# Feed-forward: residual by TensorE, second scaling on ScalarE, bias row added to x earlier; three by-query banks

## The diff under test

In the feed-forward, TensorE adds the residual into the bank of the second product (`yT` against the identity); the bias row b2 is added by VectorE as it takes the sum out, and for the last set by TensorE. The second norm's scaling, for sets 0 to 2, is done by ScalarE with scale and offset per node, and VectorE completes it (gain, then x) one slot later. GpSimd adds the bias row `ln2_b_row` to x in place, during attention. In the attention loop by-query scores rotate over banks G, A and B, values are weighed into bank F alone, and the first ten by-query units use other banks and waits.

```diff
-    s1_b, s2_b = (banks["A"], banks["B"]), (banks["C"], banks["D"], banks["E"])
-    o_b, turn_b = (banks["F"], banks["G"]), banks["H"]
+    s2_b, o_b, turn_b = (banks["C"], banks["D"], banks["E"]), banks["F"], banks["H"]
     def query_bank(n):
-        return s2_b[n % 2] if n in (6, 7) else s1_b[n % 2]
+        if n < AHEAD:
+            return banks["ABABEFCDAB"[n]]
+        return banks["GAB"[(n - AHEAD) % 3]]
...
                 pe.wait_ge(att.x_pos_ready, 2 * SETS - STREAMS + n + 1)
-            elif n in (6, 7):
-                pe.wait_ge(proj.low_ready[1], SETS)
+            elif n < 4:
+                pe.wait_ge(top_ready, n - 1)
+            elif n < 8:
+                pe.wait_ge(proj.low_ready[1 if n > 5 else 0], SETS)
+            elif n < AHEAD:
+                pe.wait_ge(top_ready, n - 5)
+            elif n == AHEAD:
+                pe.wait_ge(proj.v_ready, SETS)
             else:
-                pe.wait_ge(top_ready, n - 3 if n in (8, 9) else n - 1)
+                pe.wait_ge(top_ready, n - 2)
...
         def turn_top(m):
             pe.wait_ge(spread_ready, m + 1)
-            if m == 0:
-                pe.wait_ge(proj.low_ready[0], SETS)
-            else:
+            if m > 0:
                 pe.wait_ge(probs_ready, m * UNITS - RING + 1)
...
             if n == 0:
-                pe.wait_ge(cleared, 2)
+                pe.wait_ge(cleared, 1)
                 pe.wait_ge(proj.ones_set, 1)
             if pair == 0:
-                after(pe, oT_ready, go - 1)
+                after(pe, oT_ready, go)
             for j in range(HALF):
                 g, par = block(j)
-                inst = nc.tensor.matmul(o_b[go % 2][32 * j:32 * j + HD + 1, graph(pair)],
+                inst = nc.tensor.matmul(o_b[32 * j:32 * j + HD + 1, graph(pair)],
...
         def clear():
-            dve.wait_ge(proj.low_ready[0], SETS)
-            dve.wait_ge(proj.v_ready, SETS)
-            for b in o_b:
-                nc.vector.memset(b[:], 0.0).then_inc(cleared, 1)
+            dve.wait_ge(top_ready, 6)
+            nc.vector.memset(o_b[:], 0.0).then_inc(cleared, 1)
...
-        def first_norm(f):
-
-            s = f % 2
-            after(pool, residual_ready, f - 1)
-            pool.wait_ge(norm1.z_ready, f + 1)
-            nc.gpsimd.tensor_tensor(by_graph(gained[s][:]), by_graph(norm1.z[s][:]), every_graph(w["ln1_g_row"]),
-                                    ALU.mult).then_inc(gained_done, 1)
-            after(pool, y2_ready, f - 1)
-            pool.wait_ge(gained_done, f + 1)
-            nc.gpsimd.tensor_tensor(by_graph(residual[s][:]), by_graph(gained[s][:]), every_graph(b1b2),
-                                    ALU.add).then_inc(residual_ready, 1)
...
         def lift(f):
-            s = f % 2
-            after(pool, xo_ready, f - 1)
-            nc.gpsimd.tensor_tensor(by_graph(lifted[s][:]), graphs_of(x_sb, f), every_graph(w["ln2_b_row"]),
+            nc.gpsimd.tensor_tensor(graphs_of(x_sb, f), graphs_of(x_sb, f), every_graph(w["ln2_b_row"]),
                                     ALU.add).then_inc(lifted_ready, 1)
         def slot(f):
             if f > 0:
                 second_norm(f - 1)
-            if f < SETS - 1:
-                first_norm(f + 1)
-            lift(f)
             if f < SETS - 2:
                 first_root(f + 2)
...
+                if first or f == SETS - 1:
+                    added = range(G) if first else graphs
+                    for g in added:
+                        nc.tensor.matmul(out_bank(f, g)[:, graph(g)], yT[s][:, graph(g)], w["ident"][:],
+                                         start=g == added[0], stop=False)
                 if f == SETS - 1:
                     cols = slice(graphs[0] * P, (graphs[-1] + 1) * P)
-                    pe.wait_ge(residual_ready, f + 1)
-                    nc.tensor.matmul(out_bank(f, graphs[0])[:, cols], w["ident"][:], residual[s][:, cols],
-                                     start=True, stop=False)
+                    nc.tensor.matmul(by_graph(out_bank(f, graphs[0])[:, cols]), w["ident"][:],
+                                     w["b2_row"][:].unsqueeze(1).broadcast_to([P, G // 2, P]), start=False, stop=False)
                 for b in range(BLOCKS):
                     if half == 0:
                         pe.wait_ge(hid_ready, f * BLOCKS + b + 1)
                     for g in graphs:
                         inst = nc.tensor.matmul(out_bank(f, g)[:, graph(g)], hidden[s][:, b, graph(g)],
-                                                w["Wff2_T"][:, b, :], start=first and b == 0 and g == graphs[0],
+                                                w["Wff2_T"][:, b, :], start=False,
                                                 stop=last and b == BLOCKS - 1 and g == graphs[-1])
...
+        def scale_y2(f):
+            s = f % 2
+            act.wait_ge(offset2_ready, f + 1)
+            for g in range(G):
+                inst = nc.scalar.activation(centred2[s][:, graph(g)], y2[s][:, graph(g)], ACT.Identity,
+                                            scale=rstd2[s][:, g:g + 1], bias=offset2[s][:, g:g + 1])
+            inst.then_inc(scaled2_ready, 1)
         def slot(f):
...
             if f < SETS - 1:
                 take_y(f + 1)
+            if f > 0:
+                scale_y2(f - 1)
...
         def norm_y(f):
-            after(dve, gained_done, f - 1)
+            after(dve, norm1.z_turned, f - 1)
             normalise(nc, dve, norm1, f, y[f % 2])
...
         def second_sum(f):
             dve.wait_ge(ff_mm, 2 * f + 2)
-            dve.wait_ge(residual_ready, f + 1)
-            nc.vector.tensor_tensor(y2[f % 2][:], out_bank(f, 0)[:], residual[f % 2][:], ALU.add).then_inc(y2_ready, 1)
+            after(dve, scaled2_ready, f - 1)
+            nc.vector.tensor_tensor(by_graph(y2[f % 2][:]), by_graph(out_bank(f, 0)[:]), every_graph(w["b2_row"]),
+                                    ALU.add).then_inc(y2_ready, 1)
...
+        def offset(f):
+            s = f % 2
+            dve.wait_ge(rstd2_ready, f + 1)
+            nc.vector.scalar_tensor_tensor(out=offset2[s][:], in0=mv2[s][:, :, 0], scalar=-1.0, in1=rstd2[s][:],
+                                           op0=ALU.mult, op1=ALU.mult).then_inc(offset2_ready, 1)
+
+        def complete(f):
+            s = f % 2
+            dve.wait_ge(scaled2_ready, f + 1)
+            nc.vector.tensor_tensor(by_graph(centred2[s][:]), by_graph(centred2[s][:]), every_graph(w["ln2_g_row"]),
+                                    ALU.mult).then_inc(centred2_done, 1)
+            dve.wait_ge(centred2_done, f + 1)
+            dve.wait_ge(lifted_ready, f + 1)
+            after(dve, stored[s], (f // 2) * 16)
+            nc.vector.tensor_tensor(xo[s][:], centred2[s][:], columns_of(x_sb, f), ALU.add).then_inc(xo_ready, 1)
+
...
                 inst = nc.vector.scalar_tensor_tensor(out=xo[s][:, graph(g)], in0=centred2[s][:, graph(g)],
-                                                      scalar=rstd2[s][:, g:g + 1], in1=lifted[s][:, graph(g)],
+                                                      scalar=rstd2[s][:, g:g + 1], in1=x_sb[:, f * G + g, :],
...
-        def end(e):
-            if ENDS[e][0] < SETS - 1:
-                second_sum(e)
-            second_moments(e)
-            centre(e)
-            finish(e)
-
         def last_ends():
+            complete(SETS - 2)
             for e in range(SETS - 1, len(ENDS)):
-                end(e)
+                second_moments(e)
+                centre(e)
+                finish(e)
         def slot(f):
             if f > 0:
                 halve_y(f)
+            if f > 1:
+                complete(f - 2)
             if f < SETS - 1:
                 norm_y(f + 1)
             if f > 0:
-                end(f - 1)
+                second_sum(f - 1)
+                second_moments(f - 1)
             if f < SETS - 2:
                 begin(f + 2)
+            if f > 0:
+                offset(f - 1)
...
-            f.begin()
+            for slot in range(SETS):
+                f.lift(slot)
             f.first_root(0)
-            f.first_norm(0)
             f.first_root(1)
             for slot in range(SETS):
                 f.slot(slot)
...
             p.values(SETS - 1)
             t.queries(4)
             t.queries(6)
+            t.queries(8)
             p.mask(SETS - 1)
-            t.queries(8)
             t.turn_top(0)
...
-                if n == HEAD + 8:
+                if n == ALL_UNITS:
                     f.turn_y(0)
```

More of the change, by code:

```diff
@@ L1100, in attend @@
     HALF = HEADS // 2
-    UNITS = G * 2
+    UNITS, AHEAD = G * 2, 10
     ALL = SETS * UNITS
@@ L1283, in evacuate @@
             after(act, o_turned, go - 1)
-            nc.scalar.activation(oT[go % 2][:], o_b[go % 2][:], ACT.Copy).then_inc(oT_ready, 1)
+            nc.scalar.activation(oT[go % 2][:], o_b[:], ACT.Copy).then_inc(oT_ready, 1)
         parts = Parts()
@@ L1337, in attend @@
     parts = Parts()
```

(27 more changed lines are left out.)

## The computation

```python
h = jnp.maximum(_layernorm(x), 0.0)              # eps 1e-5
q, k, v = jnp.split(h @ Wqkv.T + bqkv, 3, axis=-1)     # 8 heads of 16
scores = jnp.einsum('bhqd,bhkd->bhqk', q * HEAD_DIM**-0.5, k)
scores = jnp.where(allowed[:, None], scores, -jnp.inf)
ctx = softmax(scores) @ v                        # heads side by side
h1 = _layernorm(h + ctx @ Wo.T + bo) * ln1_g + ln1_b
ff = jax.nn.relu(h1 @ W1.T + b1) @ W2.T + b2     # 512 hidden features
x = x + _layernorm(h1 + ff) * ln2_g + ln2_b
```

## Where the time went without the edit

| what | value |
|---|---|
| median of 3 runs | 269.76 us |
| profiled execution, its own time | 269.84 us |
| its span, slowest core (all cores) | 268.1 us (261.7 to 268.1) |
| busy share of the span: PE, DVE, ACT, POOL | 81%, 75%, 53%, 32% |
| ScalarE hands over `yT` of sets 0 to 3 (end of L1517) | 217.6, 228.8, 237.7, 250.9 us |
| VectorE starts to split it (L1560) | 217.59, 229.10, 242.86, 252.81 us |
| VectorE's last instruction ends | 264.38 us |

### Profiler output for the unedited kernel

One profiled execution on the slowest core, in us unless ns is written; L12 is line 12 of the kernel. 1 busy time (PEld: TensorE's weight loads), 2 busy tenths in 40 slices (PEclk: granted clock), 3 DMA queues, 4 the chain that ended last, 5 costly groups with the idle time before them and its releaser, 6 DMA issues.

```text
span 268.1 us, 6325 instructions; the slowest of 8 cores (261.7 to 268.1 us)
## 1 busy us (share of the span) xinstructions
PE 216.3 (81%) x2484; PEld 140.9 (53%) x2484; DVE 201.2 (75%) x586; ACT 142.0 (53%) x299; POOL 85.4 (32%) x87
## 2 busy tenths in 40 slices
PE   5598988989989586788799976896799959966780
PEld 1344544555435365576665654565567728653670
DVE  1789999998998966878999875446552475899983
ACT  3047565766556638888787662455445524512230
POOL 3202243523587511122113009700000133672641
PEclk9689999999999979999999995569999968997997
DMA  6960000000000000000001312000000000001111
GB/s 131 252 235 1 2 0 0 2 1 2 1 0 0 2 0 0 1 4 1 0 0 46 94 47 56 2 5 2 5 2 6 2 0 1 0 2 39 38 42 40
DMA packets 4254, 7.17 MB, mean 27 GB/s; under 512 B 640, under 2 KB 2432, under 8 KB 4096
## 3 DMA queue, kind: packets, MB, share of 16 engines
q1 hardware_dynamic: 4224, 6.76, 8.8%
HBM read 4.14 MB, written 1.05 MB: 19 GB/s over the span
## 4 chain that ended last, share of the span: by engine, by line
DVE 38%; PE 31%; issue 13%; ACT 9%; POOL 4%; DMA 3%; DVEq 1%; POOLq 0%; SPq 0%; ACTq 0%
DVE attn_top L1300 4%; DVE ffn_xo L1606 3%; DVE norm_z L156 3%; DMA wt_gru_pack<-in_gru_pack 3%; DVE gru_split L484 3%; DVE gru_rn L527 3%; DVE gru_state L557 3%; PE bankA L1160 2%; ACT att_probs L756 2%; DVE gru_kept L552 2%; PE bankA L1170 2%; DVE gru_split L482 2%; PE bankC L1170 2%; DVE norm_stats L121 1%; PE bankH L1267 1%
## 5 line engine op out<-in xcount | busy, mean ns | idle before, releaser
L145 POOL TENSOR_TENSOR norm_rstd<-norm_vareps,minus_half 128x4 f32<-128x4 f32 x16 | 16.7, 1046 | 54.6 <-DVE norm_vareps L131 54.6
L1300 DVE TENSOR_REDUCE attn_top<-bankA 128x4 f32<-128x512 f32 x15 | 10.3, 689 | 14.5 <-PE bankB L1170 14.4
L145 POOL TENSOR_TENSOR ffn_norm_rstd<-ffn_norm_vareps,minus_half 128x4 f32<-128x4 f32 x4 | 4.6, 1143 | 46.9 <-DVE ffn_norm_vareps L131 46.9
L121 DVE BATCH_NORM_STATS2 norm_stats<-x_sb 128x6 f32<-128x128 f32 x64 | 13.9, 279 | 4.7 <-DMA x_sb<-in_x 4.4
L574 POOL TENSOR_TENSOR gru_zh<-gru_z,gru_state 128x512 f32<-128x512 f32 x8 | 10.2, 1270 | 21.1 <-ACT gru_z L455 21.1
L1170 PE MATMUL bankB<-k,q 32*128 32x128 f16 x180 | 15.1, 239 | 0.0
L1170 PE MATMUL bankA<-k,q 32*128 32x128 f16 x180 | 15.0, 239 | 0.0
L156 DVE TENSOR_SCALAR norm_z<-x_sb,norm_mv,norm_rstd 128x128 f32<-128x128 f32 x48 | 14.4, 363 | 0.3 <-POOL norm_rstd L145 0.3
L1170 PEld LDWEIGHTS bankA<-k,q 32*128 32x128 f16 x180 | 12.1, 93 | 0.9 <-issue 0.9
L1606 DVE SCALAR_TENSOR_TENSOR ffn_xo<-ffn_centred,ffn_rstd,ffn_lifted 128x128 f32<-128x128 f32 x16 | 11.5, 774 | 1.2 <-DVE ffn_centred L1593 1.2
L1170 PEld LDWEIGHTS bankB<-k,q 32*128 32x128 f16 x180 | 12.2, 94 | 0.0
(11 more groups left out here) (370 smaller groups left out, 808.7 us busy)
## 6 DMA issues: line engine op xcount, KB each, us to landing
pack<-in_pack SPq DMA_DIRECT2D x1, 1030.5 KB, 11.1
x_sb<-in_x SPq DMA_DIRECT2D x4, 256.0 KB, 9.7
adj<-in_adj SPq DMA_DIRECT2D x4, 256.0 KB, 9.9
attn_turned<-barred SPq DMA_DIRECT2D x8, 96.0 KB, 2.1
out<-ffn_xo SPq DMA_DIRECT2D x3, 256.0 KB, 2.3
wt_gru_pack<-in_gru_pack SPq DMA_DIRECT2D x1, 579.0 KB, 8.4
attn_turned<-barred SPq DMA_DIRECT2D x8, 64.0 KB, 2.2
row_pack<-in_row_pack SPq DMA_DIRECT2D x1, 384.0 KB, 11.4
```

Of the source, the lines that this page charges most:

```text
L121: nc.vector.bn_stats(norm.stats[i % 2][:, g, :], x[:, graph(g)])
L145: nc.gpsimd.tensor_tensor(norm.rstd[s][:], norm.vareps[s][:], w["minus_half"][:], ALU.pow).then_inc(norm.rstd_ready, 1)
L1300: nc.vector.reduce_max(top[m][:, pair, 4 * half:4 * half + 4], by_graph(query_bank(n)[:]), AX.X).then_inc(top_ready, 1)
```

## Measured

Change in run time: -5.1%.

The change took the median from 269.28 us (4 runs beside it) to 255.37 us (4 runs, 254.35 to 256.90): ratio 0.9487, 95% interval 0.9428 to 0.9546. The forecast was 262.8 us with 257.5 to 267.5 as the range, so the direction held and the size did not. The profiled execution took 256.90 us; its span on the slowest core is 255.0 us, on all cores 247.1 to 255.0.

What follows compares the result with a forecast made beforehand. TensorE was taken to set the pace in the attention loop and VectorE in the feed-forward. 269.8 - 4 (feed-forward) - 3 (attention) = 262.8 us, range 257.5 to 267.5.

Steps and rivals of the forecast that it cites:

- Attention, 3 us forecast: Attention loop: a third by-query bank shortens TensorE's waits for maxima, at the full clock only; six iterations, 3 us.
- The price: Attention loop: with a third bank each pair starts one maximum, about 0.6 us, earlier.
- the confinement to the full clock: Attention loop: the third bank's gain comes only in the full-clock part, six iterations, 3 us.
- The 94%: Attention loop: TensorE was busy 9.40 of 10 us at the low clock, against 7.86 at the full clock.
- The 5.4 us of waits: Attention loop: TensorE waited 5.4 us, in seven waits, for the maxima that free a by-query bank.
- The forecast's way to slower: Clock: low stretch 20 us longer and feed-forward starting low lose about 9 us, ending at 272; chance of slower 0.08.
- Feed-forward, 4 us net forecast: Feed-forward: VectorE loses about 4 us in each of two slots, little in the third; 4 us net comes through.
- That give-back: Feed-forward's end: VectorE waits for root and ScalarE's scaling of set 2, then completes it before the last set's moments; unsized.
- the forecast's 237.5 us: Feed-forward: ScalarE could hand over set 2's feature-major y at 237.7 us, so the next slot moves from 242.9 to about 237.5.

## Afterwards

### Why the prediction was wrong in size

The forecast was 269.8 - 4 (feed-forward) - 3 (attention) = 262.8 us; the change gave 255.37. Two causes make up most of the 13.9 us. With the feed-forward part alone the kernel took 261.88 us against 268.26, 6.4 us. With a third by-query bank added to it (a bank holds scores by query until VectorE has taken their maxima), the first ten units as before, it took 257.18 us, 4.7 us more. The new opening, which is the new banks and waits of the first ten units, adds about 2.7 us (the difference of the ratios 0.9588 and 0.9487, times 269; their intervals don't overlap, but the two ran at different times). So attention gave about 7.4 us where 3 were forecast, the feed-forward 6.4 where 4 were.

**Attention, 3 us forecast: the step that failed.** It said that the third bank lets an iteration of the loop start 0.6 us earlier, but in six iterations only, those at the full clock, because TensorE was 94% busy at the low one. (Six times 0.6 is 3.6; the sum has 3.) The price held, the confinement to the full clock didn't. With the bank alone added, the pairs of maxima on one core, one pair an iteration, stood 2.22 to 2.51 us apart in place of 2.82 at the full clock, and 3.25 in place of 3.81 at the half clock. Nine of the eleven iterations got shorter, by 0.3 to 1.0 us. The loop of that core fell from 35.6 to 30.7 us with the mean clock equal at 0.90 and 0.89, by cutting the waits for maxima from 9.1 to 3.5 us; with the whole change the loop fell from 36.6 to 30.3 us (means of eight cores). The 94% was a busy share of one core from 170 to 180 us; from 162 to 168 us, at half clock too, the same core was busy 4.55 of 6 us. The 5.4 us of waits that carried the step also came from a window in which that core had spent 14 us at half clock; over its whole loop it waited 7.4 us, and a core with a shorter such stretch 9.4.

**The clock: the risk was put on the wrong side.** The forecast's way to slower had the half-clock stretch growing and the feed-forward starting low as well. But the feed-forward already started low on all eight cores before, and the stretch shrank: every core before ran 7 to 17 us at half clock around the loop's start; after, four of eight had none and the others about 3 to 7 us. What the engine had done ahead of the fall was to wait 2.0 us for the shift and the maxima; with products put into that wait, in the kernel with the feed-forward part alone, five of eight cores kept the full clock and their loop took 33.5 us in place of 35.3 or more. The Trainium skill, "TensorE: Matmul & The Clock Gate", section "What's actually happening", says that a gate sets the rate by how busy the engine has lately been; those runs agree. With two banks the new opening alone was worth nothing (261.63 us against 261.88, and the intervals overlap), and with three it left half of the cores without a fall. Why some cores with the same program fall and others don't stays open: TensorE's two waits of 1.3 us at the start of the feed-forward are the same on cores that fell and on cores that didn't, and with the feed-forward part alone, with the same waits, none fell.

**Feed-forward, 4 us net forecast: right in mechanism, too small.** It said that VectorE's final step of a set (scaling, then adding x) holds up the next set, longer with GpSimd at work beside it, and that some of the gain is given back at the end. That GpSimd's work beside VectorE stretched the final step is shown: with only that work taken out (the residual left out with it) the step went from 4.11 to 1.14 us, the stage from 49.4 us to between 38.5 and 39.8, the kernel from 269.13 to 257.55. The four parts of one such step, in the kernel before, ran from 236.68 to 237.98 us, 237.90 to 238.24, 238.16 to 239.51 and 239.44 to 240.78, beside these operations of GpSimd:

```profile
236.56 1.27 POOL L1406 TENSOR_TENSOR ffn_gained<-ffn_norm_z,row_pack 128x512 f32<-128x512 f32 x1
237.97 1.39 POOL L1410 TENSOR_TENSOR ffn_residual<-ffn_gained,ffn_b1b 128x512 f32<-128x512 f32 x1
239.33 1.31 POOL L1423 TENSOR_TENSOR ffn_lifted<-x_sb,row_pack 128x512 f32<-128x512 f32 x1
```

Three parts took 1.30 to 1.35 us, each ending about 0.15 us after the GpSimd operation beside it; the second, which started in the gap between two of them, took 0.34, and without that work every part took 0.35. The Trainium skill, "SBUF — State Buffer", section "Who interferes with whom", says that a VectorE instruction with two inputs in SBUF contends with a GpSimd one that reads SBUF. The final step is such an instruction, and these lengths agree.

So the removal is worth about 10 us of stage, and what took the work over gives back 4.0 of it, all behind the last split: root, ScalarE's scaling and completion make 9.6 us up to the last set's statistics where the plain steps made 5.6. That give-back was forecast. So was the start of the third set's split, as soon as ScalarE hands `yT` over (though the forecast's 237.5 us lay ahead of its own 237.7 for the hand-over): it came 0.04 us after the hand-over on the slowest core, where VectorE had been 5.2 us late. From the second set's split to the end the stage takes 30.9 to 31.0 us on every core, where it took 35.3: the 4 us of the forecast. What was not forecast is the first slot. From the first norm to that split it took 14.1 to 14.2 us before, with the clock falling on every core; now it takes 11.6 us at the full clock and 13.1 to 14.5 where the clock falls. At the full clock the stage takes 42.6 us, 6.9 less than before; where the clock falls at its start, 44.1 to 45.5. Products put into TensorE's waits there made it 42.6 us on all cores and the kernel 253.28 us, against 255.37.

### What to carry to other kernels

Price a GpSimd elementwise operation by what it does to VectorE's two-input operations beside it, and move it to where VectorE reads PSUM before rebuilding the work around it. Here the kernel with the bias row moved and the rest of that work left out was 11.6 us faster, the new feed-forward 6.4; but the first makes no residual, so it shows the price and not a way. When a ring of banks is the wait, count the waits in every stretch and on more than one core; the busy share of 10 us of one core does not stand for them. Look at TensorE's clock per core and stage before summing savings: where it fell behind two waits of 1.3 us at the start of the feed-forward, that stage took 1.5 to 2.9 us more.

### What the runs showed of the hardware

With the same program the clock fell on some cores and not on others: after the change, two of eight kept 1.00 as the feed-forward started and six did not, and the stage took 42.6 us or 44.1 to 45.5 accordingly. VectorE's maxima, which read PSUM, took 0.68 to 0.69 us whether GpSimd was at work beside them or not. A part of VectorE's final step, with two inputs in SBUF, took 0.35 us alone and 1.30 to 1.35 beside a GpSimd addition or product, and ended about 0.15 us after it.
